# Convolution and sums of an output stage on TensorE, wider filler products in the first steps, and the last piece's small work on VectorE

## The diff under test

Four things change. The four taps of the convolution become products with diagonal matrices on TensorE, accumulated in one bank with the down products; x3, and the two pass terms, are added there by products with the identity; ScalarE writes the result with the bias, in slot 34 of a frame that now has 35 slots (before 32). Some slots move (logits 18 to 17, search 20 to 19, `kvs` 3 to 2, and others). The filler is four products in the first 16 steps (before two), and after that two, one or none, depending on how many products the slots have in that step. In the last piece GpSimd's small operations are done by VectorE.

```diff
@@ tail_pe
-            elif k == 18:
+            elif k == 17:
                 eng.wait_ge(t_vv, p + 1)
                 eng.matmul(AB4[:, 136:136 + E], vp[:, V], w("fWr"), start=True, stop=True, skip_group_check=True)\
...
-            elif k in (29, 30):
-                q = k - 29
+            elif k in (28, 29):
+                if k == 28:
+                    eng.wait_ge(t_m2, p + 1)
+                    eng.wait_ge(t_diag, DC)
+                    eng.wait_ge(v_pad, 1)
+                for q in (2 * k - 56, 2 * k - 55):
+                    eng.matmul(AB7[:, 0:PW], diagF[:, q, :], vp[:, p * PW + q * B:(p + 1) * PW + q * B],
+                               start=(q == 0), stop=False, skip_group_check=True)
+            elif k in (30, 31):
+                q = k - 30
                 eng.wait_ge(t_m3, p + 1)
...
+                eng.matmul(AB7[:, 0:PW], w("Wd")[:, q * 128:(q + 1) * 128], m3_[i][:, q * PW:(q + 1) * PW],
+                           start=False, stop=False, skip_group_check=True)
                 if q:
-                    mm.then_inc(t_acc, 1)
+                    eng.matmul(AB7[:, 0:PW], ident, x3[:, S], start=False, stop=False, skip_group_check=True)
+            elif k == 34:
+                eng.wait_ge(t_pass46, p + 1)
+                eng.matmul(AB7[:, 0:PW], ident, m46[i][:, :], start=False, stop=False, skip_group_check=True)
+                eng.wait_ge(t_pass, p + 1)
+                eng.matmul(AB7[:, 0:PW], ident, m7[i][:, :], start=False, stop=True, skip_group_check=True)\
+                   .then_inc(t_acc, 1)
@@ tail_act
-            elif k == 19:
+            elif k == 18:
                 eng.wait_ge(t_lg, p + 1)
...
+            elif k == 34:
+                eng.wait_ge(t_acc, p + 1)
+                eng.activation(res[:, p * PW:(p + 1) * PW], AB7[:, 0:PW], ACT.Identity, bias=w("fcb")).then_inc(t_res, 1)
@@ tail_dve
                 eng.tensor_tensor(kv[i][:, :], kk[i][:, :], AB5[:, 2 * PW:3 * PW], ALU.mult).then_inc(t_v, 1)
-            elif k == 3:
                 eng.wait_ge(t_v, p + 1)
...
-            elif k == 17:
-                if p == 0:
-                    eng.wait_ge(v_pad, 1)
-                eng.wait_ge(t_vv, p + 1)
-                src, by = tap(0)
-                conv(1, eng.tensor_scalar(cva[i][:, :], src, by, w("fcb"), ALU.mult, ALU.add))
...
-            elif k == 20:
+            elif k == 19:
                 eng.wait_ge(t_rp, ROUTE * p + 2)
...
-            elif k == 22:
+            elif k == 23:
                 eng.wait_ge(t_rp, ROUTE * p + 6)
...
-            elif k == 25:
+            elif k == 24:
                 eng.wait_ge(t_tg, p + 1)
...
-            elif k == 31:
-                eng.wait_ge(t_sum, 2 * p + 2)
-                eng.wait_ge(t_acc, p + 1)
-                eng.tensor_tensor(res[:, p * PW:(p + 1) * PW], cva[i][:, :], AB7[:, 0:PW], ALU.add).then_inc(t_res, 1)
-
-        def tail_pool(eng, p, k):
+            if p == PIECES - 1:
+                small(eng, p, k)
+
+        def small(eng, p, k):
...
-            elif k == 19:
+            elif k == 18:
                 eng.wait_ge(t_tl, p + 1)
...
-            elif k == 21:
+            elif k == 20:
                 eng.wait_ge(t_rt, 5 * p + 3)
...
+        def tail_pool(eng, p, k):
+            if p < PIECES - 1:
+                small(eng, p, k)
+
+        PRODUCTS = {0: 1, 1: 1, 3: 1, 7: 1, 14: 1, 19: 1, 20: 1, 21: 1, 22: 1, 28: 2, 29: 2, 30: 1, 31: 2, 34: 2}
...
         def keep_clock(eng, c, t):
 
             free = PS[:, LB[(c + 1) % 2], 288:512] if t < PT else PS[:, (c + 1) % 2, CHB:512]
-            for i in range(DENSE):
+            n = 4 if t < PT else (2, 2, 1, 0)[min(tail_products(t), 3)]
+            for i in range(n):
                 eng.matmul(free, w("identb"), pick32[:, 0:free.shape[1]], start=False, stop=True,
```

More of the change, by code:

```diff
@@ L1054, in build @@
         LAG, RNN_FROM = 2, 12
-        DENSE = 2
         l_cp = sem("lstm_cell_psum")
@@ L1430, in build @@
         scopes.pop().close()
-        TAIL, AFTER = 32, 32
+        TAIL, AFTER = 35, 35
         PAD = (DC - 1) * B
@@ L1438, in pair @@
             return [sb(f"{name}{i}", shape, dt) for i in range(2)]
-        rr, kk, kv, kvs, cum, st, yy, sq2, rb, at, cva, cvb, m46, m7 = (
+        rr, kk, kv, kvs, cum, st, yy, sq2, rb, at, m46, m7 = (
             pair("tail_" + n, [128, PW]) for n in (
-                "r", "k", "kv", "kvs", "cum", "state", "y", "sq", "rstd", "attn", "conv", "tap", "pass", "relu"))
+                "r", "k", "kv", "kvs", "cum", "state", "y", "sq", "rstd", "attn", "pass", "relu"))
         var, lf, rs, nt, nu = (pair("tail_" + n, [128, 1]) for n in ("var", "lf", "rs", "nt", "nu"))
@@ L1457, in build @@
         t_dn, t_rp, t_pass46, v_pad = sem("tail_den"), sem("tail_route_pool"), sem("tail_pass46"), sem("v_pad")
+        diagF = sb("diag_taps", [128, DC, 128])
+        t_diag = sem("tail_diag")
         stored = sem("stored")
@@ L1621, in tail_pe @@
                 mm.then_inc(t_pick, 1)
-            elif k in (29, 30):
-                q = k - 29
+            elif k in (28, 29):
[8 more added lines that the diff above has]
+                q = k - 30
                 eng.wait_ge(t_m3, p + 1)
-                mm = eng.matmul(AB7[:, 0:PW], w("Wd")[:, q * 128:(q + 1) * 128], m3_[i][:, q * PW:(q + 1) * PW],
-                                start=(q == 0), stop=(q == 1), skip_group_check=True)
+                eng.matmul(AB7[:, 0:PW], w("Wd")[:, q * 128:(q + 1) * 128], m3_[i][:, q * PW:(q + 1) * PW],
+                           start=False, stop=False, skip_group_check=True)
                 if q:
-                    mm.then_inc(t_acc, 1)
+                    eng.matmul(AB7[:, 0:PW], ident, x3[:, S], start=False, stop=False, skip_group_check=True)
[5 more added lines that the diff above has]
+                   .then_inc(t_acc, 1)
         def tail_act(eng, p, k):
@@ L1661, in tail_dve @@
             ts = slice(p * PT, (p + 1) * PT)
-            a0 = PACK1["fcw"][0]
             V = slice(PAD + p * PW, PAD + (p + 1) * PW)
@@ L1671, in route @@
                 eng.wait_ge(t_rt, 5 * p + n)
[L1673 to L1678, removed]
             if k == 2:
@@ L1765, in tail_dve @@
                 eng.tensor_tensor(m46[i][:, :], vp[:, V], AB6[:, 2 * PW:3 * PW], ALU.mult).then_inc(t_pass46, 1)
+            elif k == 30:
                 eng.scalar_tensor_tensor(m7[i][:, :], vp[:, V], 0.0, AB6[:, 3 * PW:], ALU.max, ALU.mult)\
                    .then_inc(t_pass, 1)
-            elif k == 31:
-                eng.wait_ge(t_sum, 2 * p + 2)
-                eng.wait_ge(t_acc, p + 1)
-                eng.tensor_tensor(res[:, p * PW:(p + 1) * PW], cva[i][:, :], AB7[:, 0:PW], ALU.add).then_inc(t_res, 1)
-        def tail_pool(eng, p, k):
+            if p == PIECES - 1:
+                small(eng, p, k)
+        def small(eng, p, k):
             i = p % 2
@@ L1808, in tail_pool, with tail_products @@
                                             ALU.subtract))
+        def tail_pool(eng, p, k):
+            if p < PIECES - 1:
+                small(eng, p, k)
+        PRODUCTS = {0: 1, 1: 1, 3: 1, 7: 1, 14: 1, 19: 1, 20: 1, 21: 1, 22: 1, 28: 2, 29: 2, 30: 1, 31: 2, 34: 2}
+        def tail_products(t):
+            return sum(PRODUCTS.get(t - PT * (p + 1), 0) for p in range(PIECES))
         def keep_clock(eng, c, t):
             free = PS[:, LB[(c + 1) % 2], 288:512] if t < PT else PS[:, (c + 1) % 2, CHB:512]
-            for i in range(DENSE):
+            n = 4 if t < PT else (2, 2, 1, 0)[min(tail_products(t), 3)]
+            for i in range(n):
                 eng.matmul(free, w("identb"), pick32[:, 0:free.shape[1]], start=False, stop=True,
@@ L1904, in _ @@
                 eng.memset(vp[:, 0:PAD], 0.0).then_inc(v_pad, 1)
+                for q in range(DC):
+                    a0 = PACK1["fcw"][0] + q
+                    eng.tensor_scalar(diagF[:, q, :], ident, p1[:, a0:a0 + 1], None, ALU.mult).then_inc(t_diag, 1)
                 for t in range(T + AFTER):
```

## What the kernel has to compute

```python
# h: LSTM over x2 (128 steps); x3 = x2 + attn(h); v = x3 * gate (per batch)
scores = jax.nn.sigmoid(v @ Wr)
_, idx = lax.top_k(scores + router_bias, 2)
w = take_along_axis(scores, idx); w = w / (sum(w) + 1e-09)      # cw: w scattered over 8 experts
hid = silu(v @ Wg) * (v @ Wu)
routed = sum over e < 4 of cw[e] * (hid[e] @ Wd[e])
routed = routed + cw[4] * v + cw[6] * v + cw[7] * relu(v)
shared = conv(v, conv_w, 4 taps, causal, per channel) + conv_b
return x3 + routed + shared
...
```

## Baseline

| | before |
|---|---|
| median of 3 runs | 738.89 us (736.87 to 738.93) |
| profiled execution | 738.31 us, span 736.5 us |
| granted TensorE clock, mean | 0.941 of full |
| busy: PE, DVE, ACT, POOL | 82%, 79%, 61%, 56% |
| chain that ended last, 690 us to the end | the LSTM loop to 711 us, then both pieces' slots in turn |
| last result written (L1771) | 734.24 to 734.53 us |

### Its profile

One profiled execution on the slowest core, in us unless ns is written; L12 is line 12 of the kernel. 1 busy time (PEld: TensorE's weight loads), 2 busy tenths in 40 slices (PEclk: granted clock), 3 DMA queues, 4 the chain that ended last, 5 costly groups with the idle time before them and its releaser, 6 DMA issues. The chain is left out here.

```text
span 736.5 us, 15871 instructions
## 1 busy us (share of the span) xinstructions
PE 606.6 (82%) x5698; PEld 444.0 (60%) x5698; DVE 579.4 (79%) x1487; ACT 452.5 (61%) x1121; POOL 415.0 (56%) x416
## 2 busy tenths in 40 slices
PE   7999688687886988869778888899988889888764
PEld 4333356475654776647757777777666667666543
DVE  4432989999999999999899998446667667676674
ACT  2434888989989999899969874333333333333220
POOL 0641599997999989999998995001021111211122
PEclk9999899979999899998899999969999999999985
DMA  9102134322343123321222320000000000000000
GB/s 371 64 0 79 43 99 147 95 54 72 112 139 97 48 73 106 135 91 63 86 88 76 123 73 16 3 2 2 2 3 6 5 3 6 3 6 5 2 6 7
DMA packets 21422, 44.38 MB, mean 60 GB/s; under 512 B 2400, under 2 KB 3552, under 8 KB 20960
## 3 DMA queue, kind: packets, MB, share of 16 engines
q1 hardware_dynamic: 21344, 43.37, 18.4%
HBM read 42.31 MB, written 1.05 MB: 59 GB/s over the span
## 5 line engine op out<-in xcount | busy, mean ns | idle before, releaser
L1212 PE MATMUL PS<-cf,hC 128*128 128x128 f32 x1024 | 146.0, 289 | 29.1 <-DVE hC L1396 15.1
L1212 PEld LDWEIGHTS PS<-cf,hC 128*128 128x128 f32 x1024 | 124.7, 151 | 52.5 <-POOL hC L1369 21.1
L1149 PEld LDWEIGHTS PS<-hp,Wh 128*128 128x128 bf16 x2540 | 80.1, 97 | 77.9 <-DVE hp L1888 76.7
L1149 PE MATMUL PS<-hp,Wh 128*128 128x48 f16 x2540 | 93.1, 185 | 28.2 <-DVE hp L1888 25.8
L1852 ACT ACTIVATE gt<-PS 128x32 f32<-128x32 f32 x128 | 25.2, 197 | 138.7 <-PE PS L1149 130.9
L1369 POOL TENSOR_TENSOR hC<-p,Crow 128x1024 f32<-128x1024 f32 x43 | 101.4, 2361 | 14.0 <-DVE p L1409 11.2
L1339 POOL TENSOR_TENSOR mid<-dtu,Brow 128x1024 f32<-128x1024 f32 x43 | 102.7, 2391 | 7.6 <-DVE dtu L601 5.6
L1409 DVE TENSOR_TENSOR_SCAN p<-PS,mid 128x1024 f32<-128x1024 f32 x44 | 100.2, 2283 | 3.1 <-POOL mid L1339 1.4
L1409 DVE TENSOR_TENSOR_SCAN p<-mid,PS 128x1024 f32<-128x1024 f32 x42 | 95.3, 2277 | 3.1 <-PE PS L1241 1.8
L1291 ACT ACTIVATE PS<-dt,Aneg 128x512 f32<-128x512 f32 x130 | 84.2, 680 | 8.3 <-DVE p L1409 3.9
L1306 ACT ACTIVATE p<-dtuT,p 128x256 f32<-128x256 f32 x190 | 82.1, 498 | 1.6 <-PE PS L1235 1.6
(11 more groups left out here) (336 smaller groups left out, 1286.0 us busy)
## 6 DMA issues: line engine op xcount, KB each, us to landing
Crow<-rows_bc SPq DMA_DIRECT2D x66, 256.0 KB, 3.3
Brow<-rows_bc SPq DMA_DIRECT2D x65, 256.0 KB, 3.5
p<-pack SPq DMA_DIRECT2D x1, 4133.0 KB, 16.1
cb<-conb SPq DMA_DIRECT2D x1, 1184.0 KB, 18.5
p<-pack SPq DMA_DIRECT2D x1, 1024.0 KB, 6.9
p<-pack SPq DMA_DIRECT2D x1, 528.5 KB, 3.7
rows_bc<-dtr SPq DMA_DIRECT2D x4, 128.0 KB, 3.2
y<-res SPq DMA_DIRECT2D x8, 64.0 KB, 1.6
```

What stands on the lines that cost most here:

```text
L1149: mm = eng.matmul(into(g, WIDE), Wh3[:, i, g * 128:(g + 1) * 128], hp[:, (t - 1) % 2, part, :], start=False, stop=True, skip_group_check=True)
L1212: mm = eng.matmul(PS[:, YB[q], at:at + 128], hC[g % RING][:, h, (2 * q + b) * 128:(2 * q + b + 1) * 128], ident, start=(n == 0 and at == 0 ...
```

## On the chip

Faster: a run takes 0.6% less time than it did.

| | before | after |
|---|---|---|
| median | 738.65 us (736.87 to 738.93, 5 runs) | 733.44 us (732.24 to 735.63, 5 runs) |
| ratio after to before | | 0.994, 95% interval 0.9917 to 0.9963 |
| profiled execution | 738.31 us, span 736.5 us | 735.63 us, span 733.9 us |
| granted TensorE clock, mean | 0.941 | 0.956 |
| busy: PE, DVE, ACT, POOL | 82%, 79%, 61%, 56% | 83%, 77%, 62%, 56% |

What follows compares the result with a forecast made beforehand. The prediction took a recurrence of 128 steps, 1.91 us each undisturbed, to bound the region, followed by the output chain. 738.9 - 4.0 - 0.6 + 3.1 = 737.4, put at 737.2 us, range 732.5 to 742.0.

Steps and rivals of the forecast that it cites:

- First 16 steps: LSTM's first 16 steps: four filler products keep TensorE's clock up, adding some 0.19 us per step in idle time; about 4.0 us saved.
- The rival that the prediction named: First steps: the clock falls all the same, leaving the longer end and heavier steps, about 742 us; slower overall given 0.25.
- Steps 16 to 127: Later LSTM steps: 2.6 us gained and 2.0 us lost, net 0.6 us saved.
- separating search and scan: Once per piece, top-eight search and scan stop sharing a 2.35 us step: 0.44 us saved in six pieces, 2.6 us.
- the late copy of k: Later steps: ScalarE's output copy delays k, needed by two VectorE operations in one step: 0.4 us in five pieces, 2.0 lost.
- The end: Output stage after the last step, one chain mostly at TensorE's half clock: 3.1 us lost.
- seven more products on the chain: At the end, nine float32 products instead of two stand on the chain: seven more at 0.515 us each, 3.6 us lost.
- the 0.5 us of the gating: At the end, time the gating used to take alone, subtracted from the added products' 3.6 us.
- VectorE's gain on the small work: Last piece: VectorE does the small work in about 3.4 us in place of 5.1.
- a later start: Last piece: the previous piece's identity products and output copy delay the small work's start by about VectorE's gain.

## Looking back

### Why the prediction had the direction and was too small in size

**The main cause.** Most of the 5.2 us, 3.7 of them, were won because TensorE no longer falls to half clock in the LSTM's first steps: the first 18 steps took 39.13 us before and 35.48 after, and the granted clock from 485 to 490 us was 0.50 before and 1.00 after. With four fillers in place of two as the only change to the kernel before, these steps took 35.4 us and the kernel 734.83 us, beside 738.49 for the kernel before (ratio 0.9951, interval 0.9935 to 0.9967). With two fillers put back in the changed kernel the clock was at 0.50 again from 484 to 496 us and the kernel took 737.38 us. TensorE was busy 16.75 us of 20 ahead of the fall (458 to 478 us, before) and 18.57 of 20 in the same steps with four fillers (460 to 480 us, after), where no fall followed. The Trainium skill, in "TensorE: Matmul & The Clock Gate", section "Part 1: The HAM clock gate", puts it as "the default state is throttled, and activity releases the throttle". The traces of these steps agree with that.

**First 16 steps: right.** The prediction read 4.0 us lost in six steps and expected the wider filler to keep the clock and to fit into TensorE's idle time. Those six steps went from 15.52 to 11.77 us, and the steps ahead of them stayed at 1.91 us with the added filler. The rival that the prediction named, a clock that falls in the first steps all the same, did not show there: in all six traces of kernels with four fillers the granted clock was 1.00 from 480 to 496 us.

**Steps 16 to 127: right in kind, too small.** Predicted were 0.6 us saved, from 2.6 gained by separating search and scan and 2.0 lost to the late copy of k. Measured were 2.0 us saved over steps 18 to 127. Step by step the two traces show three terms:
- Search and scan did part: their six steps went from 2.35 to about 1.92 us each, 2.58 us together. This term was right.
- The late copy of k, with two operations of VectorE behind it, does lengthen its step, but by 0.17 us (2.08 in place of 1.91) and not by 0.4, in four steps and not in five: 0.66 us. The first step that holds both operations, ahead of any output copy, became 0.42 us longer, which the prediction had not listed.
- The convolution's operations left VectorE, for which the prediction had no term. Ten steps in which VectorE had two of them became 0.04 to 0.14 us shorter, 0.60 us together. No run moved the convolution alone.

With the search, the masks and the scaled product of k and v put back in their old slots, search and scan shared a step again, the step behind the late copy was 1.91 us although the output copy still stood ahead of k, and the stretch took 1.34 us more. That leaves 0.65 us of the gain, and the ten steps of the convolution were 0.65 us shorter in this kernel too. Single longer steps, 2.26 and 2.32 us before and 2.28, 2.32 and 2.21 after, were not taken apart. The thinner filler is not the reason, for with two fillers in every later step the stretch took 211.78 us in place of 211.57.

**The end: the step that failed.** The prediction added 3.1 us here, as seven more products on the chain at 0.515 us each less the 0.5 us of the gating, with VectorE's gain on the small work cancelled by a later start. Measured was +0.46 us in this trace, and +1.02 and +1.44 us in two others with the same program behind the last step (25.73 and 26.15 us in place of 24.71). Its terms, each counted from the trace:
- The products were priced too high. From the last weight piece to the end of the result it took 5.21 us in place of 3.53: 1.7 us more, not 3.1. The 0.515 us were a group of four products divided by four, with the last one's own run to its end in it; in a row at half clock the float32 products start 0.43 us apart (719.35, 719.78 us), and behind 730 us at full clock 0.23 (730.82, 731.05). Where all of them ran at half clock, with the small work back on GpSimd, the same stretch took 5.85 us, 2.3 more than before; the other 0.64 us went with the clock.
- VectorE's routing, from the tanh of the logits to the last weight piece, took 4.06 us in place of 5.42, 1.36 gained. Its small operations alone, from the first one on, took 3.86 us in place of 5.08, where the prediction had 3.4 in place of 5.1; no run shows the 3.4.
- The later start was real. The tanh had to stand behind the output copy of the piece ahead and started 0.85 us after its input was ready, where before it started 0.03 after. With the clock at half there (the changed kernel with two fillers in the first steps) it was 1.36 us, as much as the gain. Even so the tanh started 15.90 us behind the last step in place of 15.76, so nearly all of the gain was left.
- Two things made up for the delay. The Newton rounds, which refine the reciprocal root of the normalisation, moved to VectorE too, which the prediction left out of its sum; and the clock came back near 720 us, which it had taken to stay mostly at half. With the small work back on GpSimd alone the start came 0.56 us later, the routing took 1.14 more, and the whole end 27.51 us in place of 25.17.

**The sum.** Predicted -4.0 - 0.6 + 3.1 from 738.9, which adds up to 737.4 and was put at 737.2 us, with a range of 732.5 to 742.0; measured -3.65 - 1.99 + 0.46 = -5.18, and a median of 733.44 us. A gain of over 0.3% was given a chance of 0.42; the gain was 0.6%, and the time lies near the lower bound. Of the 3.7 us between the predicted and the measured change, 2.6 are the end and 1.4 the later steps, while the first steps gave 0.35 less than predicted. The mechanism that carried the gain was foreseen; that the end cost so little was not, and in part it is luck, for the clock came back there twice in this trace and less in others.

### What to carry to other kernels

Where a recurrence leaves TensorE partly idle, read the granted clock of each stretch beside its step time: two products more per step, with a result that nobody uses, were worth 3.7 us here, and the busy share alone hides it: from 485 to 490 us TensorE was busy 4.60 of 5 us with 59 products at half clock and 4.52 with 70 at full clock. Cost a row of products by the distance between their starts, not by a group's duration divided by its count. When work moves at the end of a kernel, list every operation that moves and follow the whole chain to the last result, with the clock at which each part will run, before two terms are said to cancel: here the two terms were equal at half clock, and what else moved and the clock decided.

### What the runs showed of the hardware that was not expected

- TensorE's clock can come back inside a chain of dependent work. With the convolution's products in the last two pieces it returned to 1.00 at 722 to 726 us, where TensorE had been busy 5.88 of the 8 us from 712 to 720, and the four products that took 2.06 us before took 1.16 us. In the changed kernel with two fillers in the first steps, whose end is the same program, it stayed at 0.50 there. What decides between the two was not tried.
- The clock was also caught low right at the start of the loop in two kernels, one with two and one with four fillers: steps 1 and 2 took 2.50 and 2.42 us, and 2.91 and 2.39, in place of 1.94 and 1.91. What sets this off was not tried.
- A chain of small operations of 128 x 8 elements behind one tanh took 4.06 us with VectorE alone and 5.20 us when GpSimd and VectorE took turns in it.
- The length of single steps repeats from trace to trace: of the 109 steps from 18 to 126, all agree within 0.02 us between the kernel before and the one with four fillers alone, whose program is the same there.
